# The causal mask of an attention's diagonal tiles, moved from TensorE's scores to GpSimd behind the exponential

### What does this kernel compute?

```python
paths = jax.nn.sigmoid(x @ Wp + bp)                      # 5 numbers for each token and head
agree = pq * pk + (1.0 - pq) * (1.0 - pk)
sim = jnp.cumprod(agree, axis=-1).sum(axis=-1) / DEPTH
sim = jnp.where(jnp.triu(ones, k=1), -jnp.inf, sim)      # causal mask
attn = jax.nn.softmax(sim, axis=-1)
ctx = jnp.einsum('bhqk,bhkd->bhqd', attn, V)
return ctx @ Wo
```

### Which lines change?

The mask tile and its matmuls are gone. The scores of a diagonal tile are computed for all its columns, the exponential is taken of them as they are, and GpSimd sets the probabilities above the diagonal to zero, in one affine_select of 128 x (2 heads x 128) for each pair of heads. The selections stand in GpSimd's program ahead of the pieces of the same pair of steps. The contexts and VectorE's sums wait for the selection in addition to the exponential, the contexts once for each pair of heads.

```diff
@@ constants
-        pool.memset(mask16[:], 0.0).then_inc(filled, 1)
...
-        pool.affine_select(out=mask16[:], in_=mask16[:], compare_op=ALU.is_ge, fill=MASKED, base=0,
-                           pattern=[[1, P]], channel_multiplier=-1)
@@ attention_programs
+    masked = [sems.enter_context(nc.semaphore(f"a_masked{i}")) for i in range(NP2)]
...
+    diagonal = [q for q, (b, c, g, j) in enumerate(steps) if j >= TT * c]
+    diagonal_number = {q: i for i, q in enumerate(diagonal)}
+
+    def wait_probs(engine, q, hp):
+
+        engine.wait_ge(exp_done[hp], q + 1)
+        if q in diagonal_number:
+            engine.wait_ge(masked[hp], diagonal_number[q] + 1)
@@ gpsimd
+        def mask(q):
+
+            for hp in range(NP2):
+                pool.wait_ge(exp_done[hp], q + 1)
+                block = probs[:, q % P_RING, hp * 2:hp * 2 + 2, lo_of(q):lo_of(q) + P]
+                pool.affine_select(out=block, in_=block, compare_op=ALU.is_ge, fill=0.0, base=0,
+                                   pattern=[[0, 2], [1, P]], channel_multiplier=-1).then_inc(masked[hp], 1)
+
         for m in range(NS // 2):
+            for q in (2 * m, 2 * m + 1):
+                if q in diagonal_number:
+                    mask(q)
             for what, *args in pieces.get(m, ()):
@@ tensor, scores
-            diag = j >= TT * c
             for i in range(2):
                 h = g * HG + hp * 2 + i
-
-                if diag:
-                    for k in range(DH, P, DH):
-                        nc.tensor.matmul(S[hp][k:k + DH, i, lo:lo + k], mem["id16"][:, k:k + DH],
-                                         mem["mask16"][:, 0:k], start=True, stop=False)
                 for k in range(0, P, DH):
-                    at = lo + k if diag else lo
-                    last = nc.tensor.matmul(S[hp][k:k + DH, i, at:CH], KT[j // TT][:, h, j % TT * P + k:j % TT * P + k + DH],
-                                            QT[:, c % 2, h, at:CH], start=not diag or k == 0, stop=not diag)
-                if diag:
-                    for k in range(0, P, DH):
-                        last = nc.tensor.matmul(S[hp][k:k + DH, i, lo + k:lo + k + DH], mem["id16"][:, k:k + DH],
-                                                mem["mask16"][:, k:k + DH], start=False, stop=True)
+                    last = nc.tensor.matmul(S[hp][k:k + DH, i, lo:CH], KT[j // TT][:, h, j % TT * P + k:j % TT * P + k + DH],
+                                            QT[:, c % 2, h, lo:CH], start=True, stop=True)
             last.then_inc(s_done[hp], 1)
@@ tensor, contexts
-            for hp in range(NP2):
-                pe.wait_ge(exp_done[hp], q + 1)
+            wait_probs(pe, q, 0)
...
             for i in range(HG):
                 h = g * HG + i
+                if i == HG // NP2:
+                    wait_probs(pe, q, 1)
@@ vector, sums
             for hp in range(NP2):
-                dve.wait_ge(exp_done[hp], q + 2)
+                wait_probs(dve, q, hp)
+                wait_probs(dve, q + 1, hp)
```

More of the change, by code:

```diff
@@ L48 @@
 QC = SEQ // CH
-MASKED = -30000.0
 UP_BANKS = 2
@@ L92, in macaron @@
             id32=sb("id32", [P, P]), id16=sb("id16", [P, P], F16),
-            mask16=sb("mask16", [P, P], F16),
             before16=sb("before16", [P, P], F16),
@@ L173, in constant_programs @@
                       x_tiles, x_in, w1_in):
-    id32, id16, mask16, before16 = mem["id32"], mem["id16"], mem["mask16"], mem["before16"]
+    id32, id16, before16 = mem["id32"], mem["id16"], mem["before16"]
     NV = NE * NK + NK + 2 * KD
@@ L210, in gpsimd @@
         pool.memset(mem["minus_half"][:], -0.5)
-        pool.wait_ge(filled, 5)
+        pool.wait_ge(filled, 4)
         for m in (id32, id16):
@@ L223, in gpsimd @@
         pool.iota(ranks[:], pattern=[[-1, NE]], base=NE, channel_multiplier=0).then_inc(filled, 1)
-        pool.wait_ge(filled, 9)
+        pool.wait_ge(filled, 8)
         pool.tensor_copy(mem["spare"][:], ids[:])
```

### What did one profiled run look like?

One profiled execution on the slowest core, in us unless ns is written; L12 is line 12 of the kernel. 1 busy time (PEld: TensorE's weight loads), 2 busy tenths in 40 slices (PEclk: granted clock), 3 DMA queues, 4 the chain that ended last, 5 costly groups with the idle time before them and its releaser, 6 DMA issues.

```text
span 1182.3 us, 32181 instructions
## 1 busy us (share of the span) xinstructions
PE 1159.9 (98%) x13005; PEld 911.6 (77%) x13005; DVE 882.0 (75%) x1928; ACT 686.3 (58%) x999; POOL 272.4 (23%) x322
## 2 busy tenths in 40 slices
PE   7999999999999989999999999999999999999998
PEld 6888899989989857555464564558888989998987
DVE  6877568888876787877779777667855468788774
ACT  4545445455444467887877778774554454545543
POOL 3661721122112000001000000006525502223322
PEclk9999999999999999999999999999999999999999
DMA  9702235343403455140552122016104315646522
GB/s 285 222 1 94 95 108 164 113 155 127 144 18 110 72 92 74 21 91 3 90 75 48 28 48 46 2 38 149 55 19 157 121 54 161 168 112 155 127 51 54
DMA packets 145006, 110.82 MB, mean 94 GB/s; under 512 B 73132, under 2 KB 132856, under 8 KB 144888
## 3 DMA queue, kind: packets, MB, share of 16 engines
q1 hardware_dynamic: 135672, 92.27, 30.3%
q0 software_dynamic: 9216, 16.85, 6.3%
HBM read 57.59 MB, written 34.73 MB: 78 GB/s over the span
## 4 chain that ended last, share of the span: by engine, by line
PE 89%; DVE 6%; issue 2%; ACT 1%; POOL 1%; DMA 0%; ACTq 0%; DVEq 0%; SPq 0%; POOLq 0%
PE f_up L294 29%; PE f_down L326 10%; PE f_down L327 10%; PE f_down L328 10%; PE a_cx L1564 8%; PE a_S L1543 8%; PE a_dn L1576 4%; PE a_misc L1500 2%; PE a_misc L1460 2%; PE f_side L1148 1%; DVE a_probs L1855 1%; PE f_side L1066 1%; DVE a_dd L1827 1%; PE f_side L1075 1%; ACT a_probs L1657 1%
## 5 line engine op out<-in xcount | busy, mean ns | idle before, releaser
L305 ACT ACTIVATE f_h<-f_up,vecT 128x512 f32<-128x512 f32 x256 | 176.6, 690 | 380.2 <-PE f_up L294 377.6
L1657 ACT ACTIVATE a_probs<-a_S 128x1024 f32<-128x1024 f32 (+3 forms) x320 | 273.2, 900 | 53.8 <-PE a_S L1547 25.7
L315 DVE TENSOR_TENSOR f_h_lo<-f_h,f_h_hi 128x512 fp32r<-128x512 f32 x256 | 176.2, 690 | 131.1 <-ACT f_h_hi L305 130.5
L1855 DVE TENSOR_TENSOR a_probs<-a_probs 128x2048 f32<-128x2048 f32 (+2 forms) x78 | 147.4, 1890 | 43.2 <-ACT a_probs L1657 34.6
L305 ACT ACTIVATE f_h_hi<-f_up,vecT 128x512 fp32r<-128x512 f32 x256 | 174.6, 682 | 0.0
L1564 PE MATMUL a_cx<-a_probs,a_V 128*32 128x512 f32 (+3 forms) x1280 | 150.0, 529 | 0.2 <-DVE a_heads L1840 0.2
L326 PE MATMUL f_down<-f_w_hi,f_h_hi 128*128 128x256 f32 x512 | 145.4, 284 | 0.3 <-DVE f_h_lo L315 0.3
L327 PE MATMUL f_down<-f_w_lo,f_h_hi 128*128 128x256 f32 x512 | 144.3, 282 | 0.0
L328 PE MATMUL f_down<-f_w_hi,f_h_lo 128*128 128x256 f32 x512 | 144.1, 281 | 0.0
L326 PE MATMUL f_down<-f_ew_hi,f_h_hi 128*128 128x256 f32 x512 | 143.3, 280 | 0.0
L327 PE MATMUL f_down<-f_ew_lo,f_h_hi 128*128 128x256 f32 x512 | 142.9, 279 | 0.0
(11 more groups left out here) (194 smaller groups left out, 2254.1 us busy)
## 6 DMA issues: line engine op xcount, KB each, us to landing
f_aT_all<-in_L_ffn_inter_w SPq DMA_DIRECT2D x32, 512.0 KB, 3.9
f_aT_all<-in_L_ffn_output_w SPq DMA_DIRECT2D x32, 512.0 KB, 4.7
slots_in<-f_zeros SPq DMA_DIRECT2D x16, 516.0 KB, 11.3
f_aT_all<-slots_in SPq DMA_DIRECT2D x16, 516.0 KB, 4.5
out<-x_all SPq DMA_DIRECT2D x9, 512.0 KB, 3.3
x_all<-in_L_attn_x SPq DMA_DIRECT2D x8, 512.0 KB, 8.9
moe_rows<-f_zeros SPq DMA_DIRECT2D x8, 512.0 KB, 8.5
a_moe<-moe_rows SPq DMA_DIRECT2D x6, 512.0 KB, 4.7
```

The lines of the kernel that those rows point to most:

```text
L305: i = self.nc.scalar.activation(to, self.up_ps[k % UP_BANKS][:], ACT.Gelu_apprx_tanh, bias=bias)
L315: nc.vector.tensor_tensor(lo, h, hi, ALU.subtract).then_inc(self.h_split, 1)
L1657: nc.scalar.activation(probs[:, q % P_RING, hp * 2:hp * 2 + 2, lo:CH], S[hp][:, :, lo:CH], ACT.Exp).then_inc(exp_done[hp], 1)
L1855: v.tensor_tensor(total, total, probs[:, (q + 1) % P_RING, :, lo:CH], ALU.add).then_inc(s["summed"], 1)
```

### What were the times without the change?

| | before |
|---|---|
| time, median of 3 runs | 1185.36 us (1183.85 to 1929.63) |
| span of the profiled execution | 1182.3 us |
| TensorE matmul busy | 1159.9 us, 98% |
| VectorE busy | 882.0 us, 75% |
| ScalarE busy | 686.3 us, 58% |
| GpSimd busy | 272.4 us, 23% |
| 560 to 600 us (attention): TensorE, VectorE, ScalarE, GpSimd | 40.00, 33.47, 32.25, 3.17 us of 40 |
| TensorE's granted clock, 560 to 600 us | 1.00 |

### What was predicted before the run?

The prediction took TensorE, nearly always busy in the attention (about 410 to 790 us), as the bound: 1185 - 6 (masks) + 5 (selections) + 14 (GpSimd's order) = 1198, with a little returned 1197 us, range 1183 to 1212.

### What happened to the run time?

Run time went up by 2.7%.

The changed kernel took 1216.34 us (median of 4 runs, 1215.74 to 1218.54) against 1184.61 us of the kernel before: a ratio of 1.0273, with a 95% interval of 1.0261 to 1.0285. It is slower by 31.7 us, beyond the forecast range. One of the four executions of before took 1929.63 us; the ratio leaves it out, and against the median of the other three (1183.85 us) the difference is 32.5 us.

The account below looks back on a forecast made before the run.

Parts of the forecast that it names:

- TensorE gains about 6 us, since wider scores give back half of what the masks held: 64 diagonal attention steps: dropping 28 mask matmuls each gives 11.5 us; scores up to 96 columns wider return about half.
- GpSimd's order makes six waits of together 14 us: Attention: selections stand behind GpSimd's power and memset instructions waiting for VectorE, delaying contexts six times, some 14 us together.
- The wait forecast at 4.5 us: First diagonal step's contexts, from 651.64 us before, would start near 656.2, behind the power running 653.21 to 655.69.
- the one forecast at 3: Wait of about 3 us behind GpSimd's power at 522.57 us, one of the six from program order.
- the one forecast at 2.4: Wait of about 2.4 us behind GpSimd's memset at 602.25 us, one of the six from program order.
- The three put at 1 to 2 us: The three other waits from GpSimd's program order, 1 to 2 us, within some 14 us for all six.
- VectorE catches up meanwhile and returns a little: During the waits from GpSimd's order VectorE catches up, returning a little: 1198 becomes 1197 us.
- A selection takes 0.45 to 0.7 us and leaves 5 us open: TensorE's blocks hide exponential plus selection, except late in a group: 0.1 to 0.3 us open, some 5 us over 16 groups.
- The case against itself: VectorE's traffic stretches selections to about 1 us, leaving half a microsecond or more open in most diagonal steps: another 15 us.

### Why was the prediction wrong?

1197 us was forecast, nearly no change, with 1183 to 1212 us as the range and a chance of 17% for a slowdown over 2%; the kernel took 1216.3 us.

**The main cause.** GpSimd works in the order of its program, and the selections stand behind powers and memsets that wait for VectorE's statistics and feature products of other chunks. TensorE's contexts wait for the selections and so for that. With the selections moved ahead of those pieces, and nothing else changed, the kernel took 1195.1 us: 21.3 us of its time came from the order. Another 16.8 us came from the selections themselves, most of it from those that stood still beside VectorE.

**The account.** Three kernels between before and after split the difference: before 1183.9 us; the mask matmuls gone, without selections, 1178.2 (-5.6); a memset of the same columns in the selections' place, ahead of the pieces, 1181.6 (+3.4 for the hop through GpSimd); true selections there 1195.1 (+13.4); the order as in the change 1216.3 (+21.3). The split between order and selections holds for this way from one kernel to the other; with selections of one column in the order of the change the kernel took 1206.8 us.

- *TensorE gains about 6 us, since wider scores give back half of what the masks held.* The net gain was right: 5.6 us. That half was given back was not measured by itself.
- *GpSimd's order makes six waits of together 14 us.* The mechanism and the count of six inside the loop were right, and their sizes came out short. The wait forecast at 4.5 us, behind the power that lasted 2.48 us before and 1.01 us after, took 3.46; the one forecast at 3 took 3.33; the one forecast at 2.4 took 2.65. The three put at 1 to 2 us took 3.33, 2.65 and 0.84, and a seventh, behind a memset ahead of the loop, 2.38 us, had been overlooked. Together 18.6 us.
- *Only waits were added up.* This is a missing term: behind five of those waits the granted clock of TensorE was 0.50 for a while, 1.2 GHz instead of 2.4. That was 8.6 us worth of work in the changed kernel, and 1.7 us with the selections moved. That VectorE catches up meanwhile and returns a little, as was forecast, no run measures by itself.
- *A selection takes 0.45 to 0.7 us and leaves 5 us open.* This step failed by the most. The mean, 0.65 us, was within the guess, but it hid two kinds: a median of 0.41 us and single ones of up to 2.54 us. The price was 3.4 + 13.4 = 16.8 us, not 5. TensorE's idle time behind the selections alone was near the forecast, 23.0 - 18.6 = 4.4 us in the changed kernel and 7.1 with the selections moved; the rest came as more busy time of TensorE, 11.3 us over the kernel without selections, a term that the forecast had at nothing. Most of the long selections stood still while VectorE ran an instruction with both operands in SBUF: beside VectorE's sums 30 of 32 selections took over 0.6 us, while 53 memsets in their place, which read nothing, took at most 0.32 us, and with the sums cut in four no selection behind them took over 0.95 us.
- *The case against itself.* The forecast named selections stretched to about 1 us by VectorE as the strongest way to a slowdown, with 15 us more and 1212 us, and took it for the less likely. The selections' cost came near it, at 16.8 us in place of 5, though not by selections of 1 us throughout: in the changed kernel 88 of the 128 took 0.45 us or less, and the other 40 raised the mean. The order's 21.3 us in place of 14 came on top.

The Trainium skill (SBUF — State Buffer, Who interferes with whom) says that a VectorE instruction with two SBUF inputs contends with a GpSimd instruction that reads SBUF, not with one that only writes. The traces agree: up to 2.54 us for a selection beside such a sum, at most 0.32 us for a memset. Read beside the kernel's sums of 2.29 us before forecasting, it points at the second kind of selection.

### What carries over to other kernels?

Before work goes to an idle engine, read what stands before it in that engine's program: an engine that is idle 90% of a stretch may be idle because its next instruction waits for somebody else, and whatever is put behind it inherits that wait; put the urgent work ahead. Price an instruction that reads SBUF on GpSimd with the rest of VectorE's two-operand instruction that may run beside it (here up to 2.3 us), not by its own 0.4 us alone; cutting that instruction up helps the selections and costs VectorE time, and here the kernel's time stayed (1195.6 against 1195.1 us). And where an engine that was hardly ever idle gets waits of 2 to 3 us, look at its clock behind them: here about 7 of the 21 us came that way.

### What did the runs show of the hardware?

TensorE's busy time grew where no matmul was added and their mean stayed. The contexts of one shape, first in the kernel without selections, then with the selections ahead of the pieces (busy us, mean ns of one | idle before):

```profile
L1564 PE MATMUL a_cx<-a_probs,a_V 128*32 128x256 f32 x128 | 9.8, 379 | 0.0
```

```profile
L1573 PE MATMUL a_cx<-a_probs,a_V 128*32 128x256 f32 x128 | 15.7, 382 | 5.4 <-POOL a_probs L1442 5.3
```

The same 128 matmuls of 380 ns cover 15.7 us instead of 9.8. The four heads of a context lie on four 32-column parts of TensorE; since the contexts wait for each pair of heads, the first two run while the other two parts have nothing, and that counts as busy. With memsets in place of the selections, and the same waits, the group took 11.4 us. Of the 16.9 us between the two spans (1177.4 and 1194.3 us), 11.3 are added busy time (1153.6 against 1164.9 us) and only 5.6 idle. A wait in front of part of the array is looked for in the busy time of a group whose mean stays the same, not in the idle time. That the half-used array is what lengthened it is read from the traces and not shown; a kernel with one wait for both pairs was not run.
